# Weight rounding split between VectorE and POOL from unit 18 on, in a fused Fourier-attention and FFN kernel

## The chip, the cores and the metric

One Trainium2 chip, eight NeuronCores, one program on all of them. Each core computes one element of the batch of 8, and the cores exchange nothing. The metric is the device time of the slowest core in microseconds. The median of three runs of the kernel before is 1496.19 us (1494.68 to 1497.41).

## The reference, cut to what matters

```python
xn = layernorm(x)                      # x: 8 x 4096 x 1024
# branch 1: rfft over chunks of 64 tokens; 4 low frequencies -> attention,
#           29 high ones -> causal conv (7 taps), gelu, pointwise matrix, gate; then irfft
s = recurrent_d1(xn)
# branch 2: both linear layers round inputs AND weights in blocks of 32
def block_quant(v):                    # along the last dim, blocks of 32
    amax  = max(abs(v_block))
    scale = 2 ** (floor(log2(max(amax, 2**-126))) - 3)
    return round(v_block / scale) * scale
h = gelu(block_quant(xn) @ block_quant(w_fc).T + b_fc)      # 1024 -> 4096
g = silu(block_quant(h) @ block_quant(w_proj).T + b_proj)   # 4096 -> 1024
out = x + s * g
```

Rounding the weights is part of what the kernel does on every run: w_fc and w_proj, 16 MB of fp32 each.

## The kernel before, in words

Every engine runs a program of its own, written out by hand as one list; semaphores with constant counts are the only order between them, and each engine takes its list strictly in order.

**Weights.** The 32 MB are cut into 32 units of 128 x 2048 fp32. `SEQ` takes the 16 units of w_fc first (n = 0 to 15), then the 16 of w_proj (n = 16 to 31). SP loads unit n to a staging place (`wst`, two places, n % 2) when `v_wfree` says that unit n-2 was read. DVE rounds it in three parts, `dve_w(e, 3n + part)`. Part 0 is the maximum of each block: for w_fc a tensor_reduce, for w_proj ACT writes absolute values in bf16 (`act_wab`, into `wab` or `g32`) and DVE folds them with four maxima and one combine. Part 1 makes two factors from the exponent bits (1/scale in `wrs`, scale in `wsc`) and multiplies the unit by 1/scale with int16 output, which rounds. Part 2 multiplies the integers by the scale into bf16. The result lies in `wq` (two places, n % 2); units of w_fc are then transposed by PE (`pe_wtr`) and evacuated by ACT (`act_wev`). SP stores each unit of 512 KB to HBM (`store_wu`), and after the first branch's convolutions loads the rounded matrices back in eight large DMAs (`WfcT` on SP, `WpjT` on POOL).

**Stage 1, four groups g.** Each has 8 subtiles of 128 tokens: LayerNorm (`dve_ln`, POOL's `pool_rstd`, ACT's `act_xnb`), a transform on PE (`pe_dft`), 16 convolutions on PE with a gelu on ACT (`pe_conv`, `act_conv`), and four pairs of pointwise products (q = 0 to 3, k = 4g + q). For each k, ACT copies the gate from PSUM (`act_gbc`), DVE multiplies both products by it into `Hg` (`dve_gate_h(k, 0)` and `(k, 1)`, counted by `v_h`), and POOL stores that half of `Hg` to HBM (`pool_hg`). `Hg` has two places, so product k waits for the store of k-2 (`hg_st`). DVE's parts of weight units are spread among these steps: 12 in each group. The last unit of a group, `pe_wtr(4g+3)`, stands in PE's list ahead of the second product of q = 3.

**Stage 2.** Projections q, k, v (`pe_qkv`), then eight attention blocks: scores on PE, `dve_max`, exponential on ACT, transposes, PV product, `dve_norm`. Before block 0 DVE does units 16, 17 and 18, evacuates k and v and copies `XlTb` to `kvw` (`dve_kv_evac`, `v_xl2`), does units 19 and 20 and part 0 of unit 21. Behind each block it does four more parts. Two of ACT's Abs passes for units stand between exponentials, by the tables `pre` and `mid`. Then the output projection, and in it the first x tile is loaded (`load_x(0)`, behind the store of unit 31 in SP's list), normalized and rounded.

**Stage 3.** 16 iterations over 256 tokens: FFN1 (psA, gelu on ACT), rounding of h on DVE, FFN2 (psB), inverse transform, silu, product and residual. The tail (`pe_proj_last`) does the last 256 tokens in two halves.

The change touches `load_wu`, `store_wu`, `wstage`, `wqs`, `dve_w`, the order in `sync_program`, `gpsimd_program`, `vector_program`, `scalar_program`, and the end of `dve_ffn`. DMAs of POOL's queue are descriptors written in software (the page's q0), those of SP and ACT are in hardware.

## Time and profile before

| | us |
|---|---|
| median of the runs shown | 1496.19 |
| profiled execution, its own time | 1495.31 |
| span of the profiled core (core 1, the slowest) | 1493.7 |
| spans of the eight cores | 1481.8 to 1493.7 |
| PE busy | 1286.4 (86%) |
| DVE busy | 1018.7 (68%) |
| ACT busy | 690.8 (46%) |
| POOL busy | 52.6 (4%) |

```profile
PE   2879888986443779999999999999999999999976
DVE  6477768568587346776776766767767767667663
POOL 3300101000000000000000000000000000000000
PEclk9989999998555889999999999999999999999988
DMA  8976755875674470121121121121211211211202
```

Each digit is the busy share of one fortieth of the span, 37 us, in tenths. From the 14th digit on PE is full: that is the FFN. The first 13 digits, 490 us, are the first branch and the weights' rounding, and there no engine is full all the time. PEclk has a valley of fives at digits 11 to 13, the attention blocks.

### The profile page before, as it was taken

Reading aid. Unit: us, or ns where it says so; the run is one execution under the profiler, and the core shown is the slowest. Engines: PE = TensorE matmul, PEld = TensorE weight load, DVE = VectorE, ACT = ScalarE, POOL = GpSimd, SP = SyncE. Lnnn points to the kernel's source line nnn. Section 1 sums busy time; section 2 is a strip of 40 time slices with the busy share of each in tenths; the row PEclk is TensorE's granted clock in tenths of the full one; section 3 lists DMA queues with packets and bytes.
Section 4 is the critical chain, followed back from the end, with each engine's and each line's share of the span. In section 5 each row is a group of like instructions: output and inputs, shape, how many; then the busy total and the mean of one; then the engine's idle time right before and its main releaser. Section 6 shows DMA issues by size and latency. Waiting matters only on the chain.

```text
span 1493.7 us, 24798 instructions; the slowest of 8 cores (1481.8 to 1493.7 us)
## 1 busy us (share of the span) xinstructions
PE 1286.4 (86%) x8592; PEld 831.2 (56%) x8592; DVE 1018.7 (68%) x1418; ACT 690.8 (46%) x1308; POOL 52.6 (4%) x91
## 2 busy tenths in 40 slices
PE   2879888986443779999999999999999999999976
PEld 1445545553222467657667567576576675665732
DVE  6477768568587346776776766767767767667663
ACT  6445646433454356436345354364363453543600
POOL 3300101000000000000000000000000000000000
PEclk9989999998555889999999999999999999999988
DMA  8976755875674470121121121121211211211202
GB/s 200 210 198 185 195 167 168 162 212 189 225 272 144 146 257 15 36 79 63 45 93 44 57 86 53 62 84 36 81 59 48 92 44 57 86 52 49 72 23 83
DMA packets 49032, 165.21 MB, mean 111 GB/s; under 512 B 6413, under 2 KB 8526, under 8 KB 44814
## 3 DMA queue, kind: packets, MB, share of 16 engines
q1 hardware_dynamic: 37214, 136.11, 28.3%
q0 software_dynamic: 11696, 27.53, 8.8%
q8 instruction: 70, 1.15, 0.3%
q14 instruction: 52, 0.43, 0.1%
HBM read 132.94 MB, written 42.21 MB: 117 GB/s over the span
## 4 chain that ended last, share of the span: by engine, by line
PE 56%; DVE 13%; DVEq 9%; DMA 8%; ACT 6%; issue 5%; SPq 1%; POOL 0%; another core or an unknown queue 0%; ACTq 0%; POOLq 0%
PE psB L911 28%; PE psA L893 16%; DMA gow<-gwT 3%; PE psA L752 2%; PE psB L781 2%; ACT h_t L1474 2%; DMA hg_s<-Hg 2%; ACT ab_t L1485 1%; DVEq L1113 1%; DVE wq L1013 1%; PE psB L928 1%; DVEq L1194 1%; DVEq L1106 1%; DVE th_t L1104 1%; PE psA L781 1%
## 5 line engine op out<-in xcount | busy, mean ns | idle before, releaser
L893 PE MATMUL psA<-xqT_t,WfcT 128*128 128x256 bf16 x4096 | 460.9, 275 | 7.7 <-ACT xqT_t L1464 5.0
L893 PEld LDWEIGHTS psA<-xqT_t,WfcT 128*128 128x128 bf16 x4096 | 403.6, 99 | 67.1 <-issue 8.4
L911 PE MATMUL psB<-WpjT,hq_t 128*128 128x512 bf16 x1920 | 421.7, 379 | 0.0
L1474 ACT ACTIVATE h_t<-psA,bfc_t 128x256 f32<-128x256 f32 x512 | 215.0, 473 | 215.1 <-PE psA L893 207.3
L911 PEld LDWEIGHTS psB<-WpjT,hq_t 128*128 128x128 bf16 x1920 | 186.7, 98 | 216.7
L1061 DVE TENSOR_TENSOR acc_t<-acc_t,ab_t 128x512 bf16<-128x512 bf16 x224 | 95.3, 426 | 170.0 <-ACT ab_t L1485 155.5
L1083 DVE TENSOR_TENSOR hq_t<-h_t,rsb_t 128x2048 int16<-128x2048 f32 x64 | 146.5, 2289 | 63.0 <-PE psB L911 60.6
L1485 ACT ACTIVATE ab_t<-h_t 128x512 bf16<-128x512 f32 x256 | 160.3, 633 | 5.4 <-DVE acc_t L1061 5.4
L1490 ACT ACTIVATE xa_t<-xa_t,nmr_t,rstd_t 128x1024 f32<-128x1024 f32 x32 | 39.6, 1238 | 127.8 <-DMA xa_t<-x 127.8
L1464 ACT CAST xqT_t<-psA 128x512 bf16<-128x512 f32 x56 | 30.1, 589 | 122.2 <-PE psA L873 122.2
L1087 DVE TENSOR_TENSOR hq_t<-hq_t,scb_t 128x2048 bf16<-128x2048 int16 x64 | 78.4, 1225 | 6.3 <-issue 0.4
L1497 ACT ACTIVATE th_t<-psB 128x1024 f32<-128x1024 f32 x32 | 32.8, 1024 | 73.4 <-DVE psB L1099 65.9
L781 PE MATMUL psB<-pwi_sb,Hbi 128*116 128x512 bf16 x256 | 61.9, 398 | 5.2 <-DMA pwi_sb<-pwiT 5.2
L781 PE MATMUL psA<-pwr_sb,Hbr 128*116 128x512 bf16 x256 | 59.6, 387 | 0.4 <-DVE Hg L1264 0.4
L1031 DVE TENSOR_TENSOR wq<-wq,wsc 128x2048 bf16<-128x2048 int16 x32 | 56.3, 1759 | 3.1
L594 PE MATMUL psB<-Fp_sb,xnb_t 128*128 128x128 bf16 x256 | 23.1, 243 | 34.5 <-ACT xnb_t L1368 27.9
L1041 DVE TENSOR_REDUCE am<-xa_t 128x32 f32<-128x1024 f32 x32 | 38.9, 1216 | 19.1 <-ACT xa_t L1490 19.1
L752 PE MATMUL psA<-cp_i,dwdg 128*128 128x448 bf16 (+6 forms) x224 | 43.9, 352 | 8.3 <-ACT Hbr L1429 7.3
L781 PEld LDWEIGHTS psB<-pwi_sb,Hbi 128*116 128x116 bf16 x256 | 34.5, 139 | 26.9 <-issue 9.1
L993 DVE TENSOR_REDUCE wam<-wst 128x64 f32<-128x2048 f32 x16 | 36.5, 2282 | 17.9 <-DMA wst<-wfcP 17.9
L781 PEld LDWEIGHTS psA<-pwr_sb,Hbr 128*116 128x116 bf16 x256 | 34.1, 134 | 23.7 <-issue 4.2
L752 PE MATMUL psA<-cp_r,dwdg 128*128 128x464 bf16 (+6 forms) x224 | 43.8, 358 | 3.1 <-ACT XlTb L1385 3.1
(148 smaller groups left out, 1338.6 us busy)
## 6 DMA issues: line engine op xcount, KB each, us to landing
xt<-x SPq DMA_DIRECT2D x32, 512.0 KB, 8.0
wst<-wfcP SPq DMA_DIRECT2D x16, 1024.0 KB, 10.3
wst<-wpjP SPq DMA_DIRECT2D x16, 1024.0 KB, 6.7
xa_t<-x SPq DMA_DIRECT2D x32, 512.0 KB, 3.5
x_t<-x SPq DMA_DIRECT2D x32, 512.0 KB, 3.6
out<-x_t SPq DMA_DIRECT2D x32, 512.0 KB, 2.6
wfc_s<-wq SPq DMA_DIRECT2D x16, 512.0 KB, 8.6
wpj_s<-wq SPq DMA_DIRECT2D x16, 512.0 KB, 5.8
```

The source lines that it names most:

```text
L752: last = e.matmul(dst[:, :, s:L], dwdg_ap(comp, KS - 1 - s, dblk), src[:, :, 0:L - s], start=(s == 0), stop=(s == KS - 1))
L781: last = e.matmul(ps[:, 512 * hf:512 * hf + 512], hb.ap()[:, c0:c0 + 116], pw.ap()[:, D * d + 512 * hf:D * d + 512 * hf + 512], start=(d = ...
L893: last = e.matmul(psA.ap()[:, 512 * (q % 4) + TT * r: 512 * (q % 4) + TT * r + TT], WfcT.ap()[:, 1024 * t + 128 * s:1024 * t + 128 * s + 128],
L911: last = e.matmul(bankB(2 * a + nh), hq_t.ap()[:, TT * t + 128 * a:TT * t + 128 * a + 128], wp4[:, 8 * nh:8 * nh + 8, t, :], start=(t == 0 ...
L1031: e.tensor_tensor(dst, dsti, scb, op=AluOpType.mult).then_inc(v_wq, 1)
L1041: e.tensor_reduce(am32.ap(), blk3(xa_t.ap()), axis=AX.X, op=AluOpType.max, apply_absolute_value=True)
L1061: e.tensor_tensor(acc_t.ap(), abp(m - 1) if q == 1 else acc_t.ap(), abp(m), op=AluOpType.max).then_inc(v_ab, 1)
L1083: e.tensor_tensor(tok3(hi, TT), tok3(h_t.ap()[:, sl], TT), rsb_t.ap().unsqueeze(1).broadcast_to([128, 8, TT]), op=AluOpType.mult).then_inc ...
L1087: e.tensor_tensor(tok3(hq_t.ap()[:, sl], TT), tok3(hi, TT), scb_t.ap().unsqueeze(1).broadcast_to([128, 8, TT]), op=AluOpType.mult).then_in ...
L1474: last = e.activation(h_t.ap()[:, TT * t:TT * t + TT], psA.ap()[:, 512 * (q % 4) + TT * r: 512 * (q % 4) + TT * r + TT], AF.Gelu, bias=bfc ...
L1485: e.activation(abp(m), h_t.ap()[:, 512 * q:512 * q + 512], AF.Abs, scale=ABS_SC).then_inc(s_ab, 1)
L1490: e.activation(xa_t.ap(), xa_t.ap(), AF.Identity, bias=nmr_t.ap()[:, n:n + 1], scale=rstd_t.ap()[:, n:n + 1]).then_inc(s_xn, 1)
```

## The change

From unit 18 on (`WP0`), part 1 masks the exponent, multiplies it by 0.125 and RND = 1.5 * 2^23 into a factor r (in `wrs` or `wam`, alternating), and adds r to the unit in its staging place: the fp32 addition rounds to a multiple of the scale. Part 2 is empty; POOL subtracts r (`pool_wr`) and writes bf16. Staging has four places from unit 18 on (`Hg` and `XlTb` are the new two), rounded units three from unit 16 on (`xnb_t` is the new one). `Hg` is stored by ACT, ahead of the gate's copy for the next k. Of units 16 and 17, ten parts stand in DVE's list in the last group or right behind it, and ACT's two Abs passes for them in q = 1 and q = 2 of that group. At the end of `dve_ffn` one skip addition (`dve_t1`) stands later.

```diff
+WP0 = 18
+RND = 1.5 * 2.0 ** 23
+    def wslot(n):
+        return n % 2 if n < 18 else (n - 18) % 4
     def wstage(n):
+        k = wslot(n)
+        if k < 2:
+            return wst.ap()[:, 2048 * k:2048 * k + 2048]
+        return (Hg if k == 2 else XlTb).ap().bitcast(F32)
+    def qslot(n):
+        return n % 2 if n < 16 else (n - 14) % 3
     def wqs(n):
+        k = qslot(n)
+        if k == 2:
+            return xnb_t.ap()
+        return wq.ap()[:, 2048 * k:2048 * k + 2048]
+    def wrnd(n):
+        return (wam.ap() if n % 2 else wrs.ap().bitcast(F32)) \
+            .unsqueeze(1).broadcast_to([128, 32, 64])
...
     def load_wu(e, n):
+        if n == 20:
+            e.wait_ge(hg_st[0], 16 * 8)
+            e.wait_ge(hg_st[1], 16 * 8)
+        elif n == 21:
+            e.wait_ge(v_xl2, 1)
+        elif n >= 22:
+            e.wait_ge(p_wq, n - 3 - WP0)
+        elif n >= 2:
             e.wait_ge(v_wfree, n - 1)
...
     def store_wu(e, n):
+        elif n >= WP0:
+            e.wait_ge(p_wq, n - WP0 + 1)
...
     def load_x(e, n):
         if n == 0:
-            e.wait_ge(v_wfree, NSEQ - 1)
+            e.wait_ge(p_wq, NSEQ - 1 - WP0)
...
-    def pool_hg(e, k):
+    def pool_wr(e, n):
+        e.wait_ge(v_wr, n - WP0 + 1)
+        if wstored(n):
+            e.wait_ge(wq_st[qslot(n)], 16 * wstored(n))
+        e.tensor_tensor(tok3(wqs(n), 64), tok3(wstage(n), 64), wrnd(n),
+                        op=AluOpType.subtract).then_inc(p_wq, 1)
...
     def dve_w(e, j):
+        elif part == 1 and n >= WP0:
+            e.drain()
+            e.tensor_scalar(wa16.ap().bitcast(I16), wa16.ap().bitcast(I16), 0x7F80, None,
+                            op0=AluOpType.bitwise_and)
+            e.drain()
+            if n >= WP0 + 2:
+                e.wait_ge(p_wq, n - WP0 - 1)
+            e.tensor_scalar_mul(wam.ap() if n % 2 else rs, wa16.ap(), 0.125 * RND)
+            e.drain()
+            e.tensor_tensor(src, src, wrnd(n), op=AluOpType.add).then_inc(v_wr, 1)
...
     def dve_ffn(e):
         dve_t1(e, n)
-        dve_t1(e, n + 1)
         dve_y(e, n)
         dve_y(e, n + 1)
         for n in (NSUB - 4, NSUB - 3):
+            if n == NSUB - 3:
+                dve_t1(e, n)
...
     def vector_program(e):
-                if q == 3:
+                if g < 3 and q == 3:
                     dve_w(e, u + 11)
                 dve_gate_h(e, k, 0)
-                if q == 1:
+                if g == 3:
+                    for p in ((6, 7), (8, 9), (10, 11, 12), (13, 14, 15))[q]:
+                        dve_w(e, u + p)
...
-        dve_wu(e, 16)
-        dve_wu(e, 17)
+        dve_w(e, 52)
+        dve_w(e, 53)
         dve_wu(e, 18)
+        dve_wu(e, 19)
...
         dve_kv_evac(e)
-        dve_wu(e, 19)
         dve_wu(e, 20)
         dve_w(e, 63)
         dve_max(e, 0)
...
+    def act_store_hg(e, k):
+        e.wait_ge(v_h, 2 * k + 2)
+        e.dma_start(out=hg_s[k], in_=Hg.ap()[0:116, 2048 * (k % 2):2048 * (k % 2) + 2048]) \
+            .then_inc(hg_st[k % 2], 16)
     def act_gbc(e, k):
         e.wait_ge(t_gbc, k + 1)
         if k >= 1:
-            e.wait_ge(v_h, 2 * k)
+            act_store_hg(e, k - 1)
...
     def scalar_program(e):
                 if q < 2:
                     act_wev(e, 4 * g + 1 + q)
-        act_wab(e, 16)
-        act_wab(e, 17)
+                if g == 3 and q in (1, 2):
+                    act_wab(e, 15 + q)
+        act_store_hg(e, 15)
         for i in range(8):
             e.wait_ge(t_q, i + 1)
             e.copy(QT.ap()[:, 512 * i:512 * i + 512], bankA(i % 4)).then_inc(s_q, 1)
-            if i == 4:
-                act_wab(e, 18)
-        for n in (19, 20, 21):
+            if i in (1, 5):
+                act_wab(e, 18 + i // 4)
+        for n in (20, 21):
             act_wab(e, n)
```

In `sync_program` the loads of units run three ahead of the stores instead of two from unit 21 on, and each large load of `WfcT` stands behind two loads and stores of units instead of ahead of them. `load_x2(0)` waits for `p_wq` 14 instead of `v_wfree` 32, and POOL's loads of kvw and qwA are no longer behind waits for `v_h`.

## Rows read from the trace of the kernel before

**Rows 1.** Busy time by stage (windows): stretch, length, each engine, PE clock, DMA share.
```profile
124.85:193.40 68.55, 61.46 (x393) 37.26 (x392) 53.18 (x78) 39.62 (x66) 8.46 (x14) 1.00 0.66 178
193.40:269.08 75.68, 64.71 (x394) 38.64 (x393) 55.54 (x80) 39.74 (x66) 6.59 (x12) 0.95 0.48 165
269.08:337.53 68.45, 59.56 (x329) 34.87 (x328) 42.35 (x41) 24.91 (x28) 3.93 (x6) 0.95 0.78 182
337.53:376.80 39.27, 23.75 (x128) 12.38 (x128) 33.98 (x64) 12.12 (x12) 0.52 (x1) 0.84 0.65 205
376.80:491.80 115.00, 55.99 (x361) 32.47 (x362) 84.91 (x162) 55.95 (x99) 0.00 (x0) 0.51 0.59 204
```

**Rows 2.** Chain of waits: start, us, what; a DMA's us go to its landing.
```profile
176.06 25.73 DMA hg_s<-Hg
...
365.94 6.63 DMA wst<-wpjP
```

**Rows 3.** Timeline of DVE and PE: start, us, engine, instruction, idle time before it.
```profile
201.88 1.23 DVE L1264 TENSOR_TENSOR Hg<-psA,gbc 116x1024 bf16<-116x1024 f32 x1 [13.52 <-DMA hg_s<-Hg]
...
213.38 6.81 PE L752 MATMUL psA<-cp_i,dwdg 128*128 128x448 bf16 x28 [4.71 <-ACT Hbr L1429]
...
318.90 1.22 DVE L1264 TENSOR_TENSOR Hg<-psA,gbc 116x1024 bf16<-116x1024 f32 x1 [7.01 <-DMA hg_s<-Hg]
```

**Rows 4.** DMA issues in 150 to 210 us: size, median us to landing.
```profile
wfc_s<-wq SPq DMA_DIRECT2D x4, 512.0 KB, 10.2
hg_s<-Hg POOLq DMA_DIRECT2D x4, 464.0 KB, 16.0
kvw_sb<-kwT POOLq DMA_DIRECT2D x1, 512.0 KB, 26.2
```

**Rows 5.** Timeline of SP: issues of DMAs.
```profile
342.47 0.33 SPq L496 DMA_DIRECT2D wst<-wpjP  x1
...
491.83 18.25 SPq L511 DMA_DIRECT2D xa_t<-x  x3
```

**Rows 6.** Timeline of DVE: one projection unit, its three parts.
```profile
343.63 1.85 DVE L999 TENSOR_TENSOR g<-g 128x1024 bf16<-128x1024 bf16 x4
...
345.88 0.18 DVE L1005 TENSOR_SCALAR wa<-wa 128x64 int16<-128x64 int16 x1
...
346.55 2.29 DVE L1013 TENSOR_TENSOR wq<-wst,wrs 128x2048 int16<-128x2048 f32 x1
348.93 1.23 DVE L1031 TENSOR_TENSOR wq<-wq,wsc 128x2048 bf16<-128x2048 int16 x1
```

**Rows 7.** Timeline of DVE and POOL, diagonals and a copy, alone and side by side.
```profile
25.07 1.22 DVE L1270 TENSOR_SCALAR dwdg<-I128b_sb,dw_t 128x128 bf16<-128x128 bf16 x7
...
33.02 3.51 DVE L1270 TENSOR_SCALAR dwdg<-I128b_sb,dw_t 128x128 bf16<-128x128 bf16 x14
...
33.40 16.38 POOL L553 TENSOR_SCALAR dwdg<-I128b_sb,dw_t 128x128 bf16<-128x128 bf16 x28
...
39.07 0.63 DVE L1222 COPY GmT<-XlTb 128x128 bf16<-128x128 bf16 x1 [2.54 <-ACT XlTb L1385]
...
126.40 0.22 DVE L1222 COPY GmT<-XlTb 128x128 bf16<-128x128 bf16 x1
```

**Rows 8.** Timeline of DVE and PE: maxima of blocks 1, 6, 7, last scores matmul.
```profile
388.58 0.69 DVE L1235 TENSOR_REDUCE mx<-psA 128x4 f32<-128x512 f32 x1 [9.72 <-PE psA L662]
...
453.78 0.68 DVE L1235 TENSOR_REDUCE mx<-psA 128x4 f32<-128x512 f32 x1
...
463.95 0.29 PE L662 MATMUL psA<-maskb,I128b_sb 128*128 128x128 bf16 x1
...
465.61 0.68 DVE L1235 TENSOR_REDUCE mx<-psA 128x4 f32<-128x512 f32 x1
```

**Rows 9.** Groups of instructions, 376.8 to 491.8: busy, mean ns, idle before.
```profile
L1448 ACT ACTIVATE g<-wst 128x2048 bf16<-128x2048 f32 x5 | 9.5, 1909 | 20.1 <-DMA wst<-wpjP 20.1
```

**Rows 10.** Timeline of DVE in the tail.
```profile
1444.15 1.29 DVE L1111 SCALAR_TENSOR_TENSOR psA<-x_t,rstd_t,psA 128x1024 f32<-128x1024 f32 x1 [0.21 <-issue]
```

79 lines of the change are left out of this document (42 added, 37 removed).

## The prediction, written before the changed kernel ran

> **What bounds the kernel now.** The table of stages comes first [rows 1]. Its columns are the stretch, its length, the busy time of PE, PEld, DVE, ACT and POOL, the clock, and the DMA share. The reader is to see three kinds of stage. Group 2 (193.40 to 269.08) takes 75.68 us where its neighbours take 68.55 and 68.45. From 337.53 to 376.80 DVE is busy 33.98 of 39.27 us and PE only 23.75. The attention blocks with the weight units between them take 115.00 us, DVE 84.91 of it, PE 55.99 at half clock. The 980 us behind them are PE's, and of them only the tail is touched.
>
> The chain of waits then names a transfer: the store of Hg issued at 176.06 holds it for 25.73 us [rows 2]. The timeline shows the damage [rows 3]. DVE stands 13.52 us before it may overwrite Hg at 201.88; LayerNorm for group 2 comes late behind it, so ACT evacuates late and PE idles 4.71 us at 213.38. The DMA view says why [rows 4]: the store shares POOL's queue with the casting loads of kvw (26.2 us to landing) and takes 16.0 us at the median, while SP's stores of 512 KB land in 10.2 in the same stretch.
>
> **The change part by part.** Positions are read along DVE's order. The sum is made against the profiled run's own 1495.31 us (span 1493.7), 0.9 below the median of 1496.19.
>
> (a) Stores of Hg go to ACT. Store k-1 stands ahead of the copy of gbc(k), where ACT already waited for the same two products, so no wait is added for k-1. Only the store that ends a group comes later, after the next group's convolutions; its slot is needed two products on. At SP's 10.2 us the store of k = 5 lands near 186, before DVE asks at 188.4 (201.88 less 13.52) [rows 3, 4]. What goes is 4.7 us (PE's idle) to 7.1 us (75.68 less 68.55) [rows 1, 3]: I take 6. Next late is DVE itself, as in group 1. POOL's queue also frees: its loads of kvw and qwA are no longer behind Hg and go a few us earlier, at no cost.
>
> (b) Sixteen DMA issues are now in ACT's order. One issue takes 0.33 us on SP [rows 5]. PE waits for ACT's copy about once or twice in a group, otherwise the issue lies beside matmuls: some 1.5 us of 5.3. Bounds 0 and 5.3.
>
> (c) Group 3 takes eight more parts of units. The order is walked with these prices: part 0 of a projection unit 2.25 us (343.63 to 345.88), old part 1 3.05, part 2 1.23 [rows 6]; a load lands in 6.6 [rows 2]. Before, DVE idled 7.01 us at 318.90 for the store of k = 12 [rows 3], and the first extra parts go there. But ACT's two Abs passes for units 16 and 17 now stand ahead of the copies gbc(14) and gbc(15). The load for unit 17 waits until part 1 of unit 15 has read its slot (about 322.7), lands at 329 and is read by 331, so gbc(15) comes at 331, the first product of k = 15 at 332. Units 16 and 17 follow before the second product ends near 341. The projections of q begin 3.5 us later than 337.53. After them DVE has less to do: units 18 and 19 cost 2.25 + 2.9 each without a part 2, and are done while PE computes k and v. Then come the evacuations (to 363.9) and unit 20 (368.9). The load of unit 21 goes over XlTb, thus waits for v_xl2 at 363.9, lands at 370.5, and is read by ACT (1.9 us) and reduced until 374.7. As that part stands ahead of the maximum of block 0 in DVE's order, the blocks wait for it. They start at 374.1 to 374.7 instead of 376.8: 2.7 us gained before any collision with POOL.
>
> (d) POOL's subtraction, 2048 elements with two fp32 inputs, isn't in the trace. From below 2.29 us, DVE's time for such an operation [rows 6]; from above sixteen of POOL's 128-column operations at 16.38/28 = 0.585 us, 9.4 us [rows 7]. I take 4.6, twice DVE's: POOL is the slower one in rows 7 too, but most of 0.585 us for so little work must be a fixed part. (The Trainium skill, GPSIMD Engine Reference, 3.1, gives 4497 ns for such an add; by it the sum would be the same.) A unit comes every 8 to 10 us, so POOL isn't the bound.
>
> What POOL does to DVE meanwhile is the disputed price. Rows 7: seven diagonal builds alone take DVE 1.22 us, fourteen beside POOL's 3.51, thus 1.07 lost in about 3.1 us, 34%; a 128-column copy alone takes 0.22 us and beside POOL 0.63, 0.41 lost of POOL's 0.585, 70%. Both are one-input operations. For the maxima and the addition with two inputs the ends are nothing and the whole 4.6. I take half, between the two rows: 2.3 us where a part 0 directly follows an addition.
>
> (e) The blocks. From the maximum of block 1 (388.58) to that of block 7 (465.61) are 77.0 us [rows 8]. Maximum and norm take DVE 3.2 us, parts 2.25 and 2.9. A period can't be under 10.5 us, the way through exponential, transposes and scores (453.78 to 464.24) [rows 8]. Blocks 0 and 3 hold parts 1, 0, 1: 3.2 + 2.9 + 2.25 + 2.9 = 11.25, plus a collision 13.55. Blocks 1 and 4 hold one unit, 8.35, POOL works under the maximum: 10.5. Blocks 2 and 5 hold parts 0, 1, 0: 10.6, with a collision 12.9. Sum 2 x 36.95 = 73.9: 3.1 us gained. ACT's waits for staged loads (20.1 us before the passes into g [rows 9]) end, as a load now has three units' time; they were part of the 77.0. One collision with unit 20's subtraction leaves of the 2.7 us in (c) 0.4.
>
> (f) The end of the chain. From block 7's maximum before: unit 31 done and stored at 491.3, x loaded at 491.83 [rows 5], 25.7 us after 465.61. Now the period, norm (1.1), the parts with a collision, then POOL's operation, as store 31 waits for it and the load of x stands behind that store on SP: 13.55 + 1.1 + 2.25 + 2.3 + 2.9 + 4.6 = 26.7. 1.0 lost. The loads of the projection weights on POOL and of the bias on SP come later too; the output projection and the first FFN matmuls, which need neither, hide them, and uncovered they would cost the same 1.0 once more.
>
> (g) Tail. The second skip addition (1.29 us and a gap of 0.21 [rows 10]) leaves the space ahead of both psB passes. The last output's loads of Hm and PE's last two passes start 1.4 us earlier.
>
> Sum: -6 + 1.5 - 0.4 - 3.1 + 1.0 - 1.4 = -8.4, 1486.9 in the profiled run, **1487.8** on the median.
>
> **Rivals.** No hindrance: POOL and DVE run side by side. For it: the loss in rows 7 is 0.2 us for each of some five POOL operations, and if it belongs to an operation's start and not to its elements, a long one costs hardly more; against it: the copy's 0.41 us in the same rows. Periods 11.25, 10.5, 10.6 make 64.7 (-12.3), the start -2.7, the end, 11.25 + 0.5 for the PV product + 1.1 + 2.25 + 2.9 + 4.6 = 22.6 (-3.1): -24.0, **1472.2**.
>
> Full exclusion, the other side: each subtraction holds DVE's next two-input operation for all its 4.6 us. POOL takes the port in the gap behind the first maximum of a part 0. A period of kind 1, 0, 1 is 3.2 + 2.9 + 4.6 + 2.25 + 2.9 = 15.85. Kind 0, 1 ends in time, with 10.5. Kind 0, 1, 0 starts its parts 1.2 late, as the subtraction before outlasts maximum and norm: 10.6 + 4.6 + 1.2, less the 0.6 that POOL waits in, 15.8. Sum 2 x 42.15 = 84.3, +7.3; the start is +1.8, as the copy of XlTb and unit 21 wait too; the end is 15.85 + 4.6 (unit 30's subtraction) + 2.25 + 2.9 + 4.6 = 30.2, +4.5. With -5.9 of (a), (b), (g): +7.7, **1503.9**. It decides from about 3.5 us of hindrance per collision on: from 2.3 to 4.6 us the sum goes up by 16.1, some 7 us for each us, and 8.4 / 7 = 1.2 uses the gain up. For it speaks the copy's 70%; against it that DVE got two of its operations through in each of POOL's. The Trainium skill (SBUF — State Buffer, Who interferes with whom) states this rule for a DVE instruction with two SBUF inputs against a POOL one that reads SBUF; rows 7 show only the one-input kind.
>
> The Hg wait stays, because store 5 lands as late from ACT's queue (16 transfer engines are full then, share 0.66 over group 1 [rows 1]): -2.4, 1493.8.
>
> **How the numbers follow.** Forecast 0.42, no hindrance 0.20, full exclusion 0.28, wait stays 0.10. POOL at 2.29 us with half hindrance gives about 1478, at 9.4 about 1509, and the forecast's own range is 1480 to 1496. The 8-in-10 range goes to both rivals: 1470 to 1506. This kernel's measurement tells 0.2% (3 us) from no change. Faster: 0.36 + 0.20 + 0.02 + 0.04 = 0.62. Same: 0.04 + 0.03 + 0.04 = 0.11. Slower: 0.27, nearly all of it exclusion.
>
> **What would show it.** (a): no DVE wait on hg_s before the first product of k = 7, group 2 at about 69 us. (c): projections of q at group 3's start + 72, ACT waiting for wst ahead of gbc(15), maximum of block 0 right behind unit 21's maxima. (d): the mean of POOL's subtraction; maxima of 0.69 us at 128x1024 lengthened where POOL runs, unchanged without it. (e): spacing of the maxima, long-short-long. (f): the load of x issued right behind POOL's last. Wrong would be the forecast if maxima or additions take whole microseconds more (exclusion), or not a bit more.

## The result, and the profile after

The changed kernel takes 1526.57 us (median of 5 runs, 1524.31 to 1558.74), the kernel before 1496.19 on the same chip: 1.0203 times as long, 95% interval 1.0190 to 1.0217. Medians in this text are over all runs of a kernel, while ratios leave out the few slow ones, in which the cores of a die show a lower clock (here the one of 1558.74). I had forecast 1487.8 with a range of 1470 to 1506. The sign is wrong, and so is the range.

The slowest core of the profiled run is core 3, its span 1525.1 us. First its stages, cut at the same events as [rows 1] (stretch, length, busy time and instructions of PE, PEld, DVE, ACT and POOL, the clock, DMA share, GB/s).

```profile
129.70:203.90 74.20, 63.48 (x393) 38.32 (x392) 54.37 (x79) 39.73 (x66) 6.18 (x10) 0.98 0.61 183
203.90:275.50 71.60, 63.34 (x394) 38.42 (x393) 54.22 (x79) 39.85 (x66) 5.29 (x9) 0.98 0.47 148
275.50:353.90 78.40, 62.25 (x330) 35.96 (x329) 49.86 (x56) 25.01 (x28) 0.87 (x1) 0.90 0.66 166
353.90:395.00 41.10, 25.99 (x128) 12.87 (x128) 28.46 (x43) 11.91 (x12) 13.53 (x3) 0.79 0.58 206
395.00:525.50 130.50, 60.01 (x384) 34.22 (x384) 101.19 (x140) 55.31 (x99) 50.84 (x11) 0.53 0.47 174
```

Group 2 is 4.1 us shorter than in [rows 1], as meant. Groups 1 and 3 are 5.7 and 10.0 longer, and the blocks 15.5 longer (130.50 for 115.00), with 22 fewer instructions on DVE (140 for 162) but 16.3 us more of busy time there. Fewer instructions that take longer are the sign of an engine that is held inside its instructions: a wait for a semaphore would stand as idle time.

The timeline of the same core shows the two places that answer [rows 3], and the wait ahead of gbc(15) (start, us, engine, instruction, idle time before it and what ended it).

```profile
186.91 1.23 DVE L1329 TENSOR_TENSOR Hg<-psA,gbc 116x1024 bf16<-116x1024 f32 x1 [6.02 <-DMA hg_s<-Hg]
...
198.36 1.23 DVE L1329 TENSOR_TENSOR Hg<-psA,gbc 116x1024 bf16<-116x1024 f32 x1 [1.15 <-DMA hg_s<-Hg]
...
258.46 1.23 DVE L1329 TENSOR_TENSOR Hg<-psA,gbc 116x1024 bf16<-116x1024 f32 x1 [3.71 <-DMA hg_s<-Hg]
...
341.82 1.91 ACT L1518 ACTIVATE g<-wst 128x2048 bf16<-128x2048 f32 x1 [13.11 <-DMA wst<-wpjP]
...
456.95 6.01 DVE L1052 TENSOR_TENSOR wab<-wab 128x1024 bf16<-128x1024 bf16 x4 [0.19 <-ACT wab L1518]
456.97 5.05 POOL L590 TENSOR_TENSOR xnb_t<-XlTb,wam 128x2048 bf16<-128x2048 f32 x1 [7.90 <-DVE XlTb L1065]
...
466.16 0.68 DVE L1300 TENSOR_REDUCE mx<-psA 128x4 f32<-128x512 f32 x1
466.45 4.49 POOL L590 TENSOR_TENSOR wq<-wst,wrs 128x2048 bf16<-128x2048 f32 x1 [4.43 <-DVE wst L1065]
466.76 1.22 DVE L1301 TENSOR_REDUCE mx<-psA 128x4 f32<-128x1024 f32 x1
468.05 2.92 DVE L1303 TENSOR_SCALAR nb<-mx 128x8 f32<-128x8 f32 x1
```

The one wait of 13.52 us for a store of Hg has become several short ones in groups 1 and 2. In the blocks the four maxima of a unit, 1.85 us in [rows 6], take 6.01 beside POOL's subtraction. The two reductions of the scores run through it at their usual 0.68 and 1.22, and the scaling of eight numbers behind them (L1303), 0.17 us when alone, takes 2.92 and ends with POOL's subtraction, at 470.9. ScalarE's exponentials, and behind them TensorE, wait for that scaling.

The cores differ by several us ahead of the q projections, so I compare means over the eight cores of each profiled run. The starts are those of the convolutions of each group, the q projections (q), the first reduction of block 0's scores (m0), the second reduction of block 7's (m7, 0.6 us behind its first), and the first fc matmul (fc). The last column is the ratio of times to the kernel before, measured on the same chip; the interval is mostly 0.3% either way and is given where it matters.

| kernel | group 0 | 1 | 2 | 3 | q to m0 | m0 to m7 | m7 to fc | ratio |
|---|---|---|---|---|---|---|---|---|
| before | 85.2 | 68.5 | 72.3 | 68.1 | 39.3 | 88.8 | 47.5 | 1 |
| after | 89.1 | 72.1 | 69.8 | 74.7 | 40.9 | 100.0 | 52.2 | 1.0203 |
| e1, before, Hg stores on ScalarE | 88.6 | 72.2 | 70.1 | 71.6 | 42.2 | 88.3 | 47.5 | 1.0063 |
| e6, before, Hg stores late on POOL | 92.3 | 81.3 | 69.4 | 66.5 | 39.2 | 88.8 | 47.6 | 1.0114 |
| e18, e1 with k and v weights later | 87.5 | 69.8 | 70.7 | 72.0 | 41.7 | 88.4 | 47.0 | 1.0081 |
| e2, after, Hg stores on POOL | 84.2 | 68.5 | 71.6 | 72.9 | 41.0 | 100.0 | 51.7 | 1.0113 |
| e3, after, subtraction on VectorE | 87.5 | 72.0 | 70.2 | 75.0 | 37.6 | 91.2 | 46.5 | 1.0067 |
| e4, after, old order of group 3 | 88.2 | 71.6 | 70.4 | 70.7 | 47.3 | 100.0 | 52.1 | 1.0205 |
| e9, after, scaling on ScalarE | 87.5 | 71.4 | 70.3 | 74.4 | 41.1 | 94.4 | 51.1 | 1.0148 |
| e10, after, POOL in four pieces | 87.9 | 72.7 | 70.1 | 75.3 | 40.0 | 94.6 | 51.1 | 1.0149 |
| e7, staging and tail only | 83.9 | 68.6 | 71.0 | 67.2 | 38.4 | 83.3 | 42.9 | 0.9891 |
| e11, e7 with two result places | 83.5 | 68.6 | 71.8 | 67.6 | 38.8 | 83.2 | 42.8 | 0.9919 |
| e8, e7 with new order of group 3 | 83.8 | 68.6 | 70.7 | 71.9 | 35.4 | 83.3 | 43.2 | 0.9921 |
| e14, e8, unit 17's pass later | 84.3 | 68.5 | 72.2 | 71.5 | 35.3 | 83.3 | 42.9 | 0.9941 |
| e16, e14, unit 16's pass later | 84.0 | 68.5 | 70.9 | 69.8 | 36.0 | 83.3 | 42.9 | 0.9922 |
| e12, e7, k, v and o weights later | 84.2 | 68.5 | 68.4 | 66.3 | 43.9 | 83.3 | 43.0 | 0.9901 |
| e13, e7, k and v weights later | 83.5 | 68.5 | 68.4 | 69.2 | 38.5 | 83.3 | 42.8 | 0.9898 |
| e15, e14 with e13 | 84.0 | 68.5 | 68.4 | 72.3 | 36.1 | 83.3 | 42.8 | 0.9912 |
| e17, e16 with e13 | 83.7 | 68.5 | 68.4 | 69.7 | 35.8 | 83.3 | 43.0 | 0.9897 |

Groups that no edit touched repeat within 1 to 2 us (group 0 with the stores on POOL as before: 83.5 to 85.2, group 2 in e7 and its like: 70.7 to 72.2); the blocks within 0.5. Smaller differences than these I don't interpret.

### The profile page after: what moved, and what is told of

Its sections match the earlier page's. It is cut to its first block, busy times and chain, and to the rows that moved or that the text cites. A ratio compares the mean times of both kernels' runs of the same rounds, so it can differ in the third digit from the quotient of the medians.

```text
span 1525.1 us, 24782 instructions; the slowest of 8 cores (1503.9 to 1525.1 us)
## 1 busy us (share of the span) xinstructions
PE 1295.0 (85%) x8592; PEld 834.3 (55%) x8592; DVE 1036.3 (68%) x1390; ACT 690.3 (45%) x1308; POOL 108.1 (7%) x89
## 3 DMA queue, kind: packets, MB, share of 16 engines
q1 hardware_dynamic: 37214, 136.11, 26.7%
## 4 chain that ended last, share of the span: by engine, by line
PE 57%; DVE 12%; DMA 11%; ACT 7%; DVEq 7%; issue 5%; POOL 0%; another core or an unknown queue 0%; ACTq 0%; SPq 0%; POOLq 0%
PE psB L964 27%; PE psA L946 16%; DMA hg_s<-Hg 3%; PE psA L805 3%; DMA gow<-gwT 3%; PE psB L834 2%; ACT h_t L1544 2%; ACT ab_t L1555 1%; DVEq L1177 1%; DVE th_t L1168 1%; PE psB L981 1%; DVE wab L1052 1%; DVEq L1170 1%; DVE g L1052 1%; DVE x_t L1185 1%
## 5 line engine op out<-in xcount | busy, mean ns | idle before, releaser
L834 PE MATMUL psB<-pwi_sb,Hbi 128*116 128x512 bf16 x256 | 66.2, 418 | 8.1 <-DMA pwi_sb<-pwiT 5.9
L1567 ACT ACTIVATE th_t<-psB 128x1024 f32<-128x1024 f32 x32 | 32.8, 1024 | 72.3 <-DVE psB L1163 64.0
L647 PE MATMUL psB<-Fp_sb,xnb_t 128*128 128x128 bf16 x256 | 24.0, 249 | 38.8 <-ACT xnb_t L1432 29.0
L805 PE MATMUL psA<-cp_r,dwdg 128*128 128x464 bf16 (+6 forms) x224 | 43.9, 358 | 3.1 <-ACT XlTb L1449 3.1
L757 PE MATMUL psB<-I128b_sb,Ob 128*128 128x128 bf16 x32 | 4.7, 300 | 49.2 <-DVE Ob L1315 49.2
L1329 DVE TENSOR_TENSOR Hg<-psA,gbc 116x1024 bf16<-116x1024 f32 x16 | 19.6, 1223 | 38.5 <-PE psA L834 16.9
```

The source lines that it names most:

```text
L805: last = e.matmul(dst[:, :, s:L], dwdg_ap(comp, KS - 1 - s, dblk), src[:, :, 0:L - s], start=(s == 0), stop=(s == KS - 1))
L834: last = e.matmul(ps[:, 512 * hf:512 * hf + 512], hb.ap()[:, c0:c0 + 116], pw.ap()[:, D * d + 512 * hf:D * d + 512 * hf + 512], start=(d = ...
```

## The experiments

### The stores of Hg: e1, e2, e6, e18

e1 does this part of the change alone, e2 undoes it alone.

```diff
-                pool_hg(e, 4 * g + q)          # POOL's list (e1; e2 the other way round)
+            act_store_hg(e, k - 1)             # ScalarE's, ahead of the copy of gbc(k)
```

> The kernel before with one part of the change alone: the 16 stores of Hg leave POOL's list and are issued by ScalarE, store k-1 ahead of the copy of gbc(k), store 15 ahead of the maxima of unit 16. Theory (late stores): in the changed kernel groups 0 and 1 hold no other edit, and they got 3.9 and 3.6 us longer (means of eight cores: 85.2 to 89.1, 68.5 to 72.1), while group 2, which in the kernel before held the waits behind the k and v weights, got 2.4 us shorter (72.3 to 69.9). So this kernel should reach its q projections about 5 us later than before, VectorE should wait for a store of Hg four times and not twice, and the time should be about 1501.5 us (1499 to 1504). Rival (my prediction's step a): the stores no longer stand behind the k and v weights, -6 us, 16 issues at 0.25 us on ScalarE cost 1.5: 1491.7 us (1489 to 1494); the longer groups 0 and 1 of the changed kernel would then come from the heavier load of the DMA engines or from chance.

> The changed kernel with the 16 stores of Hg back in POOL's list, where the kernel before has them; everything else as changed. Late stores: groups 0 and 1 return to 85.2 and 68.5 us, group 2 to about 72.3, so 5 us less ahead of group 3, and group 3 itself a little shorter, since its first two stores come sooner: 1521 us (1518 to 1523). Rival (step a of the prediction holds, the loss lies elsewhere): 4.5 us more than the changed kernel, 1531 us.

e1: 1505.76 us against 1495.30, ratio 1.0063 (1.0038 to 1.0088). The q projections come 7.8 us later, with 3.4, 3.7 and 3.5 us in groups 0, 1 and 3 and -2.2 in group 2. e2: 1515.14 us, ratio 1.0113 against 1.0203, q projections 8.9 us earlier than in the changed kernel. So by the q projections this part costs 8 to 9 us in both settings, where I had -4.5. At the first fc matmul it is 10.1 us in e1 (519.2 for 509.1 in the mean) and 9.2 in e2 (529.1 for 538.3). The timeline of e1, core 1:

```profile
104.85 0.69 DVE L1186 BATCH_NORM_STATS2 bns<-xt 128x6 f32<-128x512 f32 x1 [2.99 <-DMA xt<-x]
...
184.71 1.23 DVE L1258 TENSOR_TENSOR Hg<-psA,gbc 116x1024 bf16<-116x1024 f32 x1 [5.78 <-DMA hg_s<-Hg]
...
196.11 1.23 DVE L1258 TENSOR_TENSOR Hg<-psA,gbc 116x1024 bf16<-116x1024 f32 x1 [1.10 <-DMA hg_s<-Hg]
...
256.92 1.23 DVE L1258 TENSOR_TENSOR Hg<-psA,gbc 116x1024 bf16<-116x1024 f32 x1 [4.38 <-DMA hg_s<-Hg]
...
346.43 1.91 ACT L1447 ACTIVATE wab<-wst 128x2048 bf16<-128x2048 f32 x1 [4.80 <-DVE Hg L1258]
...
348.44 1.86 DVE L993 TENSOR_TENSOR wab<-wab 128x1024 bf16<-128x1024 bf16 x4 [2.44 <-ACT wab L1447]
```

In group 0 it is not a store but a load of x that comes late, by 2.99 of the 3.4 us that the group loses (2.2 in the mean of the cores). The last two lines are the 2.9 us between q and m0 in e1: to issue the store of Hg 15 ScalarE waits for the last product, its pass over unit 16 stands behind that, and VectorE idles for it (3.3 us in the mean). The changed kernel has this pass inside the group, so there q to m0 is the same with and without ScalarE's stores (40.9, e2 41.0). What costs group 3 its 3.5 us in e1 is not shown. The next run was to tell whether late issue or the queue is the cause.

```diff
-                pool_hg(e, 4 * g + q)
+                if q >= 1:
+                    e.wait_ge(t_gbc, 4 * g + q + 1)
+                    pool_hg(e, 4 * g + q - 1)
+                if q == 3:
+                    pool_hg(e, 4 * g + q)
```

> The kernel before with the stores of Hg still in POOL's list and on its queue, but each (the last of a group excepted) released only when TensorE has made the next gbc, which is when ScalarE's list let it go in the run with the stores on ScalarE; the k and v weights are also loaded as early as there. Lateness theory: the loss of that run (+3.4 us in group 0, +3.7 in group 1, +3.5 in group 3, -2.2 in group 2; +10.5 us of time) comes from the later issue, so groups 0 and 1 are again 88 and 72 us, the time 1502 to 1506 us. Rival (the queue): in that run a load of x took 8.6 us from issue to landing at the median in place of 6.5 to 8.0 and a store of Hg 10 in place of 7, because ScalarE's queue takes its turns beside SyncE's, while POOL's is behind; then groups 0 and 1 stay at 85.2 and 68.5 here, group 2 keeps its gain, and the time is 1493 us (1491 to 1496).

1512.51 us, ratio 1.0114. That looked like the lateness theory, but group 1 got 81.3 us, not 72, and the issue times say it is another delay. In e1 a store is issued 0.1 to 1.2 us after its product (one of group 3 up to 2.0), but the last of a group 24.6. In the kernel before it is 0.5 to 0.6. In e6 the first store of groups 0 to 2 is issued 11 to 13 us late, because it now stands behind POOL's two rstd operations for the next tiles. So e6 shows what such a delay costs, and says nothing on e1. The last run asked again, with the issue times left alone:

```diff
-                if g == 1 and q == 0:          # e1, the loads of the k and v weights on POOL
+                if g == 1 and q == 3:
+                    e.wait_ge(v_h, 16)
```

> The kernel before with the stores of Hg on ScalarE (1505.8 us) and one more edit: POOL loads the weights of k and v only when the last product of group 1 is made. The traces put right what I had taken the loss for: the stores of Hg on ScalarE are issued 0.1 to 1.2 us after their product, no later than on POOL (0.5), except the last of a group (24.6), while the run with the late stores on POOL held the first store of a group back by 11 to 13 us; so it showed what lateness costs, and not why ScalarE's stores cost. Theory (shares of the transfer engines: on a queue of its own a store of Hg is no longer ahead of the k and v weights in POOL's order but beside them, and beside SyncE's loads): without these weights the stores of group 1 land soon, VectorE's waits for them at 186 and 198 us go, group 1 returns from 72.2 to about 68.5 us and group 2 to 68.5, while group 0, where the gate and pointwise weights are loaded beside x, stays at 88.6 us: 1499 us (1497 to 1502). Rival (the last store of a group, 24.6 us late, holds the second product after it): group 1 stays at 72 us and the time at 1503 to 1506 us.

1503.49 us, ratio 1.0081, in the range of the rival and not to be told from e1's 1.0063. But group 1 fell from 72.2 to 69.8 us, 2.4 of the 3.7, and in it VectorE's waits for stores from 6.8 to 2.3 us in the mean, so the weights beside the store are most of that group's loss. They are not all: VectorE still waits 3.69, 0.54 and 4.09 us for stores on core 1, and group 2 has 70.7 us, not 68.5. My mechanism was incomplete. What holds in every run with the stores on ScalarE is the transfers. Queues between 85 and 125 us on core 1 (packets, MB, share of the 16 engines' time; q1 is SyncE's, q0 POOL's, q10 ScalarE's) and issues (queue, count, size, median us to landing), the kernel before:

```profile
q1 hardware_dynamic: 1475, 6.86, 61.7%
q0 software_dynamic: 432, 1.43, 12.5%
...
xt<-x SPq DMA_DIRECT2D x5, 512.0 KB, 7.4
hg_s<-Hg POOLq DMA_DIRECT2D x3, 464.0 KB, 7.5
```

e1:

```profile
q1 hardware_dynamic: 1361, 6.37, 50.8%
q10 hardware_dynamic: 316, 1.26, 9.4%
...
xt<-x SPq DMA_DIRECT2D x5, 512.0 KB, 9.5
```

The five loads of x take 9.5 us to land in place of 7.4 (9.4 in e18), and VectorE then waits 2.99 us for one of them. Over all eight cores the median of these loads is 5.5 to 6.7 us in every kernel with the stores on POOL and 8.4 to 9.0 in every one with the stores on ScalarE. The number of queues is not the reason: in these 40 us POOL's queue moves nothing in e1, so in both kernels SyncE's transfers have one other queue beside them, and less is moved in e1 (7.65 MB for 8.31), not more. The Trainium skill (DMA: Bandwidth & Descriptors, Queues, rings and completion order) says that each transfer engine goes round the queues it has work for. With two queues at work in both kernels that alone gives no difference here, and no run here shows the turns themselves. So that the stores make SyncE's loads late from ScalarE's queue is shown, and why is not.

### POOL's arithmetic: e3, e5, e9, e10

```diff
-            e.tensor_tensor(src, src, wrnd(n), op=AluOpType.add).then_inc(v_wr, 1)
+            e.tensor_tensor(src, src, wrnd(n), op=AluOpType.add)
+            e.drain()
+            ...
+            e.tensor_tensor(dst, src, wrnd(n), op=AluOpType.subtract).then_inc(p_wq, 1)
```

> The changed kernel with the subtraction of units 18 to 31 on VectorE behind its addition (one more 128x2048 instruction of some 2.3 us there), POOL empty; four staging places, three result places and all orders stay. Theory (exclusion: whatever VectorE has next stands until POOL's 4.5 to 5.0 us are over, some 4.2 us per unit and more where the small scaling of the maxima is caught): VectorE has 2.3 us more per unit in place of 4.2 and more, so from maxima 0 to maxima 7, which took 99.4 us on every core, about 93 us (91 to 96), from maxima 7 to the first fc matmul about 50 in place of 53, the time about 1517 us (1513 to 1520). The scaling of the maxima takes 0.17 us eight times out of eight. Rival (the blocks are long because a result and a staging place come free only when POOL is through, so loads and stores are late): VectorE's own subtraction ends 2.3 us after the addition in place of 4.6, which moves loads by 2.3 us only, and VectorE carries 2.3 us more per unit than in the changed kernel: blocks of 99 to 104 us, 1526 us or more.

1506.72 us, ratio 1.0067 against 1.0203: with more work on VectorE the kernel is 1.3% faster. m0 to m7 is 91.2 us (93 expected), and all three stretches with units in them shrink: 3.3, 8.8 and 5.7 us. The rival is dead. I compare e2 with e8 for the whole price of POOL's way of rounding: they differ in the rounding alone, with the waits that hang on it, and from q on it is 5.6 + 16.7 + 8.5 = 30.8 us.

The bench measured the disputed price by itself.

> Not the kernel: a bench of its own that computes nothing of the reference (it ends with a copy of x to the output). Five instructions on POOL, each alone at first (the subtraction of the changed kernel, 128x2048 float32 and a broadcast 128x64 to bfloat16; the same in four pieces of 512 columns; a 128x2048 scaling with one input; a copy; a memset), and none at all, beside nine on VectorE, repeated back to back: 128x512 bfloat16 maximum, 128x2048 float32 addition with a broadcast, 128x8 scaling, 128x64 bitwise and, 128x512 copy, 128x2048 maximum over 32 (all from SBUF), 128x512 maximum, 128x256 product and 128x4 reciprocal (from PSUM). Theory (whole-instruction exclusion, whatever VectorE's form): beside the subtraction any VectorE instruction with an SBUF input, the 128x8 scaling of 0.17 us too, that begins once POOL runs lasts until POOL's 4.5 us are over, those that read PSUM keep their alone times; with four pieces VectorE gets a turn between them, so that single instructions last at most some 1.5 us and POOL's sum stays near 4.6. Rival (sharing at half speed): VectorE's instructions last 1.3 to 2 times their alone time beside POOL's, and POOL's last longer too, none is held for 4 us. On POOL's one-input copy and its memset the first theory leaves it open; in the prediction I took only a second SBUF input on VectorE's side as a ground for standing, and by that the 128x8 scaling would keep its 0.17 us.

Its instructions on VectorE, core 0, by line (count, then ns at least, median and at most; the first seven beside POOL's subtraction, then one beside its four pieces, the last two beside its memset):

```profile
L71 DVE TENSOR_TENSOR vo<-vb x16: 425/426/4559, 83.8 to 95.5; 128x512 bf16<-128x512 bf16 x16
L74 DVE TENSOR_TENSOR vf<-vin,r x3: 2293/2293/6425, 96.6 to 105.5; 128x2048 f32<-128x2048 f32 x3
L78 DVE TENSOR_SCALAR n<-m x24: 171/172/4322, 108.4 to 118.3; 128x8 f32<-128x8 f32 x24
L83 DVE COPY vo<-vb x24: 293/293/4426, 130.6 to 143.1; 128x512 bf16<-128x512 bf16 x24
L85 DVE TENSOR_REDUCE vf<-vin x3: 2286/2286/2287, 144.1 to 148.8; 128x64 f32<-128x2048 f32 x3
L88 DVE TENSOR_REDUCE r<-ps x8: 691/692/692, 151.8 to 157.5; 128x4 f32<-128x512 f32 x8
L91 DVE TENSOR_TENSOR ob<-ps,c x12: 424/425/425, 158.9 to 164.3; 128x256 bf16<-128x256 f32 x12
...
L78 DVE TENSOR_SCALAR n<-m x24: 171/172/1144, 202.1 to 211.6; 128x8 f32<-128x8 f32 x24
...
L71 DVE TENSOR_TENSOR vo<-vb x16: 425/426/426, 440.0 to 447.5; 128x512 bf16<-128x512 bf16 x16
L78 DVE TENSOR_SCALAR n<-m x23: 172/173/1854, 456.3 to 463.8; 128x8 f32<-128x8 f32 x23
```

The median is the instruction alone, the maximum the one that was caught. Beside the whole subtraction exactly one instruction in a series is caught, and it waits until POOL is through. The maximum of two inputs (L71), the addition (L74), scaling and copy from SBUF are held. A reduction from SBUF, and the three kinds that read PSUM, are not. Here the first theory, which had any SBUF input standing, is wrong for the reduction. My prediction was wrong for the scaling. It goes the other way too: in the trial with the 2.29 us additions POOL's subtraction took 6.59 us in place of 4.49, as it waited for the first of them. POOL's memset, 1.80 us, holds the scaling but not the maximum of two SBUF inputs. The Trainium skill (SBUF — State Buffer, Who interferes with whom) has all of this: scaling, copy and cast can take both ports, a reduction on this chip can't, two SBUF inputs collide with a POOL instruction that reads, not with one that only writes, and whoever issues first has the pair for the whole instruction. I had used its sentence on two inputs and passed over the one on scaling.

Is it the caught scaling, or VectorE's sum? e9 and e10 ask this on the changed kernel.

```diff
-        e.tensor_scalar_mul(nb.ap()[:, 8 * (b % 2):8 * (b % 2) + 8], m, -0.125)   # VectorE
+        e.activation(nb.ap()[:, 8 * (b % 2):8 * (b % 2) + 8],                    # ScalarE
+                     mx.ap()[:, 8 * (b % 2):8 * (b % 2) + 8], AF.Copy, scale=-0.125)
```

> The changed kernel, but the scaling of the eight maxima by -0.125 (128x8, 0.17 us on VectorE alone) is done by ScalarE ahead of its exponentials; nothing else differs. In the bench this very form was held 4.3 us beside POOL's subtraction, and in the changed kernel it took 2.92 us in some blocks, with ScalarE's exponentials and then TensorE behind it. Theory (the held scaling is what stretches the blocks whose period was 10.5 us before): three or four of the seven periods lose 2.8 us each, maxima 0 to 7 in 89 to 92 us where the changed kernel has 100.0, the time 1517 us (1514 to 1520). Rival (VectorE's own total sets the periods, and what is held there is only passed to the next SBUF instruction): the next maximum of the tree or the reciprocal stands in its place, maxima 0 to 7 in 97 to 100 us, 1524 us or more.

```diff
-        e.tensor_tensor(tok3(wqs(n), 64), tok3(wstage(n), 64), wrnd(n), ...
+        for c in range(4):
+            last = e.tensor_tensor(tok3(wqs(n), 64)[:, 8 * c:8 * c + 8, :], ...
```

> The changed kernel with POOL's subtraction of a unit in four instructions of 512 columns in place of one of 2048. In the bench one piece took 1.26 us beside VectorE and 4.9 us went by for four, and a VectorE instruction beside them was held 1.1 us at a time and got its turn between two pieces, in place of 4.3 to 4.6 us in one. Theory (exclusion by the instruction, and what counts is the one small instruction that is caught): the scaling of the maxima is held 1.1 us at most, the tree's instructions share the standing: maxima 0 to 7 in 94 to 97 us in place of 100.0, the time 1521 us (1518 to 1524). Rival (the sum of the standing counts): POOL takes the port for the same 4.5 to 4.9 us per unit, so 99 to 101 us and 1526 us.

They took 1514.48 and 1515.86 us, ratios 1.0148 and 1.0149 (the kernel with the change: 1.0203), m0 to m7 94.4 and 94.6. By the blocks e9 lies between its two theories and e10 in the range of its first; the time of e9 is in the first theory's range too, that of e10 below it. The distances of the maxima (first reduction to first reduction), averaged over the cores, say why (plain numbers worked out from the traces, us):

```
before     11.78 12.54 13.48 12.12 12.61 13.88 11.82
after      11.78 15.23 13.30 14.93 15.93 13.30 14.93
e9         11.81 14.96 10.59 15.02 15.82 10.59 15.03
e10        11.78 14.72 11.29 14.76 15.41 11.29 14.76
e7         11.78 12.54 10.87 12.18 12.61 10.87 11.82
```

A caught scaling stretches two periods by 2.7 us each, not three or four. The other four stay at 15: there the tree of maxima is held by POOL's subtraction, whoever does the scaling. e10 has the same subtraction in four pieces, which hold the caught scaling for less (0.90 us long in place of 2.92), and gains about as much. A timeline of e9, core 3:

```profile
457.82 4.50 POOL L590 TENSOR_TENSOR wq<-wst,wam 128x2048 bf16<-128x2048 f32 x1 [5.20 <-DVE wst L1065]
458.44 0.69 DVE L1300 TENSOR_REDUCE mx<-psA 128x4 f32<-128x512 f32 x1 [0.82 <-PE psA L715]
459.05 1.22 DVE L1301 TENSOR_REDUCE mx<-psA 128x4 f32<-128x1024 f32 x1
460.69 0.21 ACT L1453 ACTIVATE nb<-mx 128x8 f32<-128x8 f32 x1 [4.32 <-DVE mx L1301]
460.97 0.37 ACT L1458 ACTIVATE Pex<-psA,nb 128x128 bf16<-128x128 f32 x1
```

ScalarE scales and exponentiates while POOL is in the middle of its subtraction.

### The staging places: e7, e11

e7 keeps the four staging places, SyncE's new order of loads and stores that goes with them, the three result places and the tail, and undoes the rest.

```diff
-            e.wait_ge(p_wq, n - 3 - WP0)       # load of unit n >= 22
+            e.wait_ge(v_wfree, n - 3)
...                                             # old multiplications, orders and stores of Hg
```

> The changed kernel without three of its parts: the stores of Hg are in POOL's list, the order in and behind group 3 is that of the kernel before, and all units are rounded the old way (VectorE multiplies to int16 and back to bfloat16, POOL has no arithmetic). What remains of the change: four staging places and three result places from unit 18 on, and the order of the last four subtiles. Exclusion theory (POOL's arithmetic is the whole loss of the blocks): maxima 0 to 7 in 86 to 88.8 us, as before, the first fc matmul not later than before, the tail 1.5 us shorter, the time 1492 us (1489 to 1495). Rival (the additional staging and result places themselves cost, since their loads crowd the DMA engines in the blocks): maxima 0 to 7 in over 92 us, over 1498 us.

1477.08 us, ratio 0.9891 (0.9862 to 0.9921): 1.1% faster than the kernel before and better than either theory. I had expected only that nothing is lost. The blocks are 5.5 us shorter, the end of the chain 4.6. The groups of instructions that answer [rows 9], in e7, core 3, 380 to 465 us (after the first bar the busy us and mean ns, after the second the idle us before):

```profile
L1506 ACT ACTIVATE g<-wst 128x2048 bf16<-128x2048 f32 x3 | 6.0, 1992 | 0.0
...
L1506 ACT ACTIVATE g<-XlTb 128x2048 bf16<-128x2048 f32 x2 | 3.9, 1960 | 0.0
```

The 20.1 us that ScalarE stood for staged loads in [rows 9] are gone, and the periods of 13.48 and 13.88 us are now 10.87.

```diff
-        return n % 2 if n < 16 else (n - 14) % 3   # result places
+        return n % 2
```

> The kernel with the old rounding, the old order of group 3, the stores on POOL and the extra staging places, which took 1477.1 us against 1494.8 of the kernel before, with two result places as before in place of three; the four staging places stay. In it maxima 0 to 7 took 83.3 us (88.8 before) and from maxima 7 to the first fc matmul 42.9 (47.5 before). Theory (the loads were late: with two staging places load n+2 waits for unit n to be read): nearly all of it stays, maxima 0 to 7 in 83 to 85 us, 1478 us (1476 to 1481). Rival (the results were late: VectorE's multiplication of unit n waited for the store of unit n-2): maxima 0 to 7 back at 87 to 89 us, 1489 us (1486 to 1493).

1481.30 us, ratio 0.9919 (0.9891 to 0.9948), with every stage behind the q projections as in e7 to 0.4 us. So the gain is not the third result place's. It is the loads', by more places and SyncE's new order together, which no run separates.

### The order of group 3: e4, e8, e14, e16

> The changed kernel with the order of the kernel before in and behind group 3: parts of units 14 and 15 between the products as before, units 16 and 17 and ScalarE's two passes over them behind the group, unit 19 behind the evacuation of k and v. Theory (the crowded group: ScalarE stands 13 us for the load of unit 17 ahead of the copy of gbc(15), and VectorE's products of Hg wait for it): group 3 returns from 74.7 to about 68 us on the mean of the cores (-7), and two units of some 6.5 us each on VectorE stand again between the group and the first maxima, which costs 3 to 5 us of it: 1523 us (1520 to 1526). Rival (group 3 is long because of its Hg stores alone): its length stays at 73 to 75 us and the units come on top: 1531 us.

> As the run before it, but with the changed order in and behind group 3 (units 16 and 17 between its products, 18 and 19 ahead of the evacuation of k and v). From the runs so far: group 3 was 72.9 us with the changed order and the stores on POOL, 68.1 in the kernel before, so +4.8; from the q projections to maxima 0 it was 37.6 us with the subtraction on VectorE, and the old rounding is 0.9 us per unit shorter there, so 35 to 37 in place of 39.3. The sum is 1.5 us above the run with the old order: 1494 us (1490 to 1497). Rival (my prediction's step c: with the products two units sooner the blocks begin 2.7 us sooner): 1489 us.

e4: 1527.54 us, ratio 1.0205: 4.0 us less in group 3 and 6.4 more from q to m0, no gain where I had expected 3. e8: 1482.36 us, ratio 0.9921, group 3 4.7 us longer than in e7, q to m0 3.0 shorter. Without POOL's arithmetic the new order is thus 1.7 us worse by the stages, and m0 comes later, not sooner; the intervals of e7 and e8 overlap. For the cause, ScalarE's passes over the units were moved behind the copies of gbc, first that over unit 17, then that over unit 16.

```diff
-                if g == 3 and q in (1, 2):
-                    act_wab(e, 15 + q)
+                if g == 3 and q == 1:          # e14; in e16 unit 16 behind gbc(15), with
+                    act_wab(e, 16)             # VectorE's first part of it in quarter 3
+        act_wab(e, 17)                         # behind the group
```

> The kernel of 1482.4 us (old rounding, changed order in and behind group 3, stores of Hg on POOL) with one edit: ScalarE's pass over unit 17 moves from ahead of its copy of gbc(15) to behind the group. In the trace of 1482.4 us ScalarE stood 9.87 us for the load of unit 17 there, in the changed kernel 13.11. Theory A (ScalarE's stand in front of gbc(15) lengthens group 3): group 3 goes from 71.9 to about 68 us, 1478.5 us. Theory B (VectorE's order does it: in the third quarter three parts of units 15 and 16 stand between the two products, 310.88 and 319.94 us, so that TensorE's last product of the group begins 5 to 7 us later; ScalarE's copy came only 1.2 us after the second of them): group 3 at 70.5 to 71.9 us, and what ScalarE saves there it pays behind the group, where VectorE then waits for unit 17: 1482 us.

> The kernel of the run with unit 17's pass behind the group (1482.65 us, group 3 71.5 us), with unit 16 as well taken from ahead of the last copies: ScalarE passes over it behind its copy of gbc(15) in place of ahead of gbc(14), and VectorE's first part of it goes from the third quarter to the fourth. All parts of units 14 and 15 and three of unit 16's stay inside the group. In the trace of that run ScalarE stood 5.13 us for the load of unit 16 and VectorE idled 8.05 us for gbc(14) behind it, which the move of unit 17 alone could not touch. Theory A2 (ScalarE's pass over unit 16 is what lengthens the group): 68 to 69 us in place of 71.5, q projections to maxima 0 some 35 to 37 us, the time 1479 us (1477 to 1481). Theory B (VectorE carries too much between the products, whichever wait it meets): the idle time goes and the products come no sooner, group 3 at 70.5 to 72 us, 1482 us.

e14: 1482.65 us, ratio 0.9941, group 3 71.5 for 71.9, so the 9.87 us (13.11 in the changed kernel) that ScalarE stood for unit 17 cost the group next to nothing. e14's timeline, core 3:

```profile
317.72 1.91 ACT L1505 ACTIVATE wab<-wst 128x2048 bf16<-128x2048 f32 x1 [5.13 <-DMA wst<-wpjP]
...
320.70 1.22 DVE L1321 TENSOR_TENSOR Hg<-psA,gbc 116x1024 bf16<-116x1024 f32 x1 [8.05 <-ACT gbc L1496]
...
331.07 1.01 ACT L1496 COPY gbc<-psB 116x1024 f32<-116x1024 f32 x1 [10.55 <-DVE Hg L1321]
```

ScalarE is free long before 331.07 and still waits 10.55 us for VectorE's product, which stands behind three parts of units. The pass over unit 16 does hold gbc(14), and VectorE idles 8.05 us. e16: 1479.25 us, ratio 0.9922, group 3 69.8 us. That is between the theories: of the excess over e7's 67.2 (4.3 in e14) 1.7 us go with unit 16's pass, and 2.6 are left, which I put down to VectorE's parts between the products without a run that shows it. e16 also moves VectorE's first part of unit 16, so the pass alone is not measured, and by time e16 can't be told from e8 or e14.

### The weights ahead of a store: e12, e13, e15, e17

The stall that the change meant to end, a store behind weights in POOL's queue, can also be ended by moving the weights.

```diff
-                if g == 1 and q == 0:          # k and v weights, behind the store of Hg 4
+                if g == 1 and q == 3:          # behind that of Hg 7 (e13; e12 moves the
                     load_w(e, kvw...           # output weights as well, behind Hg 15)
```

> The same kernel of 1477.1 us (old rounding, old order of group 3, stores of Hg on POOL, four staging and three result places), and two weight loads move in POOL's list: those of k and v from behind the store of Hg 4 to behind the store of Hg 7 (the last of group 1), that of the output projection from ahead of the store of Hg 12 to behind that of Hg 15. Theory (a store of Hg lands late because it stands in POOL's queue behind weights; that was the stall which the change meant to take away): the one wait of 10.5 us at 197.5 us and the one of some 6 us in group 3 go, but most of them is slack of VectorE (in the run with the stores on ScalarE group 2 got 2.2 us shorter, not 10): group 2 in 68.5 to 69.5 us in place of 71.0, group 3 a little under 67.2, the time 1474 us (1472 to 1476). Rival (the weights then land beside the loads of group 2 and of the rounding and make those late): no gain, 1477 us or more.

> As the last run (which took 1478.9 us, the same as without its edit, 1477.1), but of its two moves that of the k and v weights alone; the weights of the output projection are again loaded ahead of the store of Hg 12. In the last run group 2 fell from 71.0 to 68.4 us and all cores began the q projections within 323.9 to 327.2 us, but from there to maxima 0 it took 43.9 us in place of 38.4: ScalarE stood 7.0, 6.1 and 6.7 us for the loads of units 18 to 20, which shared the DMA engines with 2 MB of output weights. Theory (two effects): the gain in group 2 stays and the loss goes, q projections at 327 us, 38.4 us from there to maxima 0, the time 1474 us (1472 to 1476). Rival (the q projections that come earlier by 2.6 us find the weight loads no earlier, so that the gain is given back ahead of maxima 0 whatever loads beside): 40 to 41 us there, 1477 us.

e12: 1478.95 us, ratio 0.9901. Group 2 falls to 68.4 us as group 1 before it, and the cores start their q projections within 3.3 us of each other (9.5 in e7). Then 5.5 us are lost ahead of m0. Timeline of ScalarE in e12, core 3:

```profile
343.48 1.91 ACT L1506 ACTIVATE wab<-wst 128x2048 bf16<-128x2048 f32 x1 [7.03 <-DMA wst<-wpjP]
...
352.91 1.91 ACT L1506 ACTIVATE g<-wst 128x2048 bf16<-128x2048 f32 x1 [6.07 <-DMA wst<-wpjP]
...
361.54 1.91 ACT L1506 ACTIVATE wab<-Hg 128x2048 bf16<-128x2048 f32 x1 [6.72 <-DMA Hg<-wpjP]
```

The 2 MB of output weights now land beside the units' loads. e13 moves the k and v weights alone: 1475.69 us, ratio 0.9898 (0.9881 to 0.9914). q to m0 is back at 38.5, group 2 at 68.4, but group 3 has 69.2 us in place of 67.2, so most of the gain is given back there, and the ratio is e7's. I expected 1474 (1472 to 1476). The trace tells where it goes, e13, core 3:

```profile
311.70 1.23 DVE L1321 TENSOR_TENSOR Hg<-psA,gbc 116x1024 bf16<-116x1024 f32 x1 [9.28 <-DMA hg_s<-Hg]
```

It is the stall of group 2 once more, now in group 3, where the output weights stand ahead of the store of Hg 12. In e7 four of the eight cores wait for that store, 5.8 to 6.3 us each; in e13 seven do, 5.2 to 9.8 us; in e12, which moved these weights too, none, and its group 3 is the shortest of all (66.3). Why the output weights take longer to land in e13 (32.8 us against 29.2, slowest cores) is not shown.

> Both edits of this call in one kernel: old rounding, changed order in and behind group 3 with ScalarE's pass over unit 17 behind the group, stores of Hg on POOL, k and v weights behind the store of Hg 7. By the sums of the two theories above: 1482.4 less 3 for the weights, less 4 (theory A) or less 0 (theory B): 1475.5 or 1479.5 us. It tells whether the two gains add, and it stands against the run with the old order and the moved weights for the best kernel.

> The same edit on the kernel with the k and v weights behind the store of Hg 7 (1476.7 us, group 3 72.3 us). By A2: 1473.5 us, which would be the shortest of all. By B: 1476.5 us.

e15: 1476.70 us, ratio 0.9912, between its two sums; e17: 1475.89 us, ratio 0.9897 (0.9870 to 0.9924), nearer to B's 1476.5, though its group 3 is 2.6 us shorter than e15's. In e17 the first fc matmul comes earliest of all, at 490.6 us in the mean (e7 493.8, e13 492.7, before 509.1). By time e7, e13 and e17 can't be told apart; each is 1.0% to 1.1% faster than the kernel before, and some 3% faster than the changed one. e7 is the smallest edit of the three.

## Why the prediction was wrong

By the means over eight cores the first fc matmul comes 29.2 us later (509.1 to 538.3). The kernels after, e2, e8, e7 and before differ by one part each, and from one to the next it moves by 9.2 us for the stores of Hg, 33.6 for the rounding with POOL (30.8 from q on), 1.7 for the order of group 3 and -15.3 for the staging places (-11.2 from q on; the 4.1 ahead of q, where e7 edits nothing, are of the size by which untouched groups differ). That these sum to 29.2 follows from the chain and proves nothing; a second measurement is there for the stores alone, e1's 10.1.

- (a), stores on ScalarE, -6: failed. With (b) it was -4.5, measured 8 to 9 by the q projections, 9.2 to 10.1 by the first fc matmul. (b) was not measured alone; an issue took 0.25 us where it counted 0.33. The step priced the landing of a store by SyncE's 10.2 us in [rows 4], as if another queue brought its own bandwidth. The DMA share of 0.66 in [rows 1] spoke against that, and I gave it one rival that ended at -2.4, with no loss. It also let the stores stand alone: what came late in group 0 was a load of x, which the step never names. That no wait is added on ScalarE's list but for the last store of a group held: 0.1 to 1.2 us from product to issue.
- (c), group 3, +3.5: group 3 got 6.6 us longer, where e1 has 3.5 from the stores alone and e8 against e7 4.7 from the order. The size is near; the mechanism I gave is not. ScalarE's wait for unit 17 was forecast and came (13.11 us), and moving it away gained nothing. The second half, that the blocks then start 2.7 us sooner, failed too: with 3.5 us lost ahead of q it needed q to m0 to get 6.2 us shorter, and in e8 against e7, without POOL's arithmetic, it got 3.0 shorter, so that the blocks start 1.7 us later by the stages.
- (d), the subtraction's length: right, 4.49 to 5.05 us for 4.6.
- (d), the hindrance: failed, and it is the largest term. I took 2.3 us per collision, half of POOL's time; it is the whole, 4.16 us on the maxima (6.01 for 1.85). The row that could have told was the copy in [rows 7], 0.41 us lost of POOL's 0.585. The fourteen diagonals spoke against it: beside POOL's operations, one behind the other without a gap, two of them got through in each. Beside the 4.49 us subtraction nothing of the kind got through, and why short operations let VectorE in is not shown. The rival of full exclusion was priced with 0.28.
- (e), the blocks: forecast 73.9 us from m1 to m7, exclusion 84.3, measured 87.65 on the slowest core. By the means, the periods with parts 1, 0, 1 took 15.2 and 15.9 (rival 15.85), those with 0, 1, 0 took 14.9 (rival 15.8): the rival's, or a little less. The periods with one unit took 13.3 each where both forecast and rival have 10.5, 5.6 us in two, and that is a term in neither: the one-input scaling lasted 2.92 us in place of 0.17. Together it is 3.3 us more than the rival. The forecast kept that 10.5 because POOL would work under the maximum. That the loads' waits end was right, and by e7 worth 5.5 us in the blocks and 4.6 behind them, where the forecast had 3.1 us gained in the blocks and 1.0 lost behind.
- (f), the end: forecast 26.7 us from block 7's first maximum to the load of x, exclusion 30.2, measured 31.1. The 25.7 before, from which it counted 1.0 lost, is 26.2 by [rows 5] and [rows 8]; 4.9 were lost.
- (g), the tail: -1.4 forecast. From the last fc matmul to the end the slowest cores took 83.4 us before and 81.9 after; over all cores it is 83.3 to 83.7 and 79.9 to 82.2. The gain is there, its size only roughly known.

Of the rivals, full exclusion was the right one for POOL and VectorE, at 1503.9. It misses 1526.6 by 22.7, of which some 13 to 14 are the stores of Hg that it took over from the forecast with -4.5, and 3.3 the blocks. All rivals for POOL's step shared this one, so no case of mine reached the true time.

## What to carry to other kernels

Before arithmetic moves to POOL beside a busy VectorE, list what VectorE issues next by kind and place: beside a subtraction like this one VectorE pauses for its whole length (4.49 us), unless it reduces or reads PSUM, and a 0.17 us instruction in the chain between two other engines is as well caught as a large one. Here 1.2 us saved on VectorE per unit bought up to 4.5 us of standing. A store that lands late behind a large load need not be helped by a queue of its own: here, with the transfer engines two thirds busy, group 2 gained 2.2 us by it and the others lost 10.6, as loads that were due came later. Moving the large load that stands in front brought group 2 to 68.4 us, but look where that load lands next: the whole kernel didn't get measurably faster by it. And take a change with five parts apart before judging it: the staging places, with SyncE's order and the short edit of the tail, are worth 1.1% alone.

## What the runs showed of the hardware

- Beside a 4.49 us POOL subtraction that reads SBUF a 128x8 scaling took 4.32 us in place of 0.17, a bfloat16 copy 4.43 for 0.29, a two-input maximum 4.56 for 0.43. A reduction of 128x2048 from SBUF kept its 2.29 us, and so did three kinds that read PSUM.
- The exclusion is by the instruction and works both ways. With POOL's work in four pieces of 1.26 us one VectorE instruction gets in between two pieces; the short ones, 0.17 to 0.43 us alone, then last at most 1.33 us. A 2.29 us addition in progress made POOL's whole subtraction last 6.59.
- A POOL instruction that only writes holds a scaling (1.85 us for 0.17, beside a memset of 1.80) and lets a two-input maximum run (0.43).
- Stores of Hg moved to ScalarE's queue raised the time to landing of SyncE's loads of x from 7.4 to 9.5 us over the same 40 us, with one other queue at work beside SyncE's in both kernels.
- What stays open: what makes that difference between the two queues, what costs group 3 its 3.5 us in e1, and why the output weights land later when the k and v weights move (e13).
